# Adding the quarter turn to the cosine's table indices on GpSimd instead of VectorE

### What is the reference?

```python
def _lookup_sin_cos(theta):
    sin_t, cos_t = _lut_tables()
    idx = jnp.mod(jnp.round(theta * (LUT_SIZE / TWO_PI)), LUT_SIZE).astype(jnp.int32)
    return (sin_t[idx], cos_t[idx])
wavelength = 1.0 + jnp.abs(W)
theta = x[..., None, :] / wavelength + B_param
sin_theta, cos_theta = _lookup_sin_cos(theta)
cos_sum = jnp.sum(cos_theta * attn_cos, axis=-1)
sin_sum = jnp.sum(sin_theta * attn_sin, axis=-1)
out = jnp.einsum('bsn,dn->bsd', cos_sum, proj_cos_w) + jnp.einsum('bsn,dn->bsd', sin_sum, proj_sin_w)
return jax.nn.silu(out)
```

### What does the change do?

For each of the 256 groups the addition of 256 (a quarter of the table) to 128 x 2320 integers of 16 bits is moved from VectorE to GpSimd, with a semaphore of its own. VectorE's mask of both halves waits for it. GpSimd's addition stands at the end of the group's own tick; for groups 0 to 3 it stands after the ticks, with the GpSimd addition that ends the trig layer between the first and the second.

```diff
--- before.py
+++ after.py
@@ -78,7 +78,8 @@
 FRONT_ACT = ("h0", "x1Ta", "x1Tb", "pT", "qT0", "qT1", "qT2", "qT3", "x2Ta", "x2Tb")
 FRONT_DVE = ("bn1", "ln1", "x1", "zg0a", "zg0b", "zg1a", "zg1b", "masked", "wnew", "bnew", "h1", "bn2", "ln2", "x2")
 FRONT_POOL = ("eps1", "rstd1", "hb", "eps2", "rstd2", "h1hold")
-TRIG_DVE = tuple(f"{s}{g}" for g in range(NI) for s in ("k", "add", "and"))
+TRIG_DVE = tuple(f"{s}{g}" for g in range(NI) for s in ("k", "and"))
+TRIG_SHIFT = tuple(f"shift{g}" for g in range(NI))
 TRIG_ACT = (*(f"{s}{g}" for g in range(NI) for s in ("cos", "sin")), "csT", "silu")
 TRIG_PE = (*(f"{s}{g}" for g in range(NI) for s in ("mmcos", "mmsin")), "proj")
 TRIG_POOL = ("h2",)
@@ -314,6 +315,7 @@
         e_pe, e_dve = sem("embed_pe"), sem("embed_dve")
         f_pe, f_act, f_dve, f_pool = sem("front_pe"), sem("front_act"), sem("front_dve"), sem("front_pool")
         t_pe, t_act, t_dve, t_pool = sem("trig_pe"), sem("trig_act"), sem("trig_dve"), sem("trig_pool")
+        t_shift = sem("trig_quarter_shifted")
         b_pe, b_act, b_dve, b_pool = sem("back_pe"), sem("back_act"), sem("back_dve"), sem("back_pool")
         n_dve, n_pool = sem("norm_dve"), sem("norm_pool")
         r_pe, r_act, r_dve, r_pool = sem("route_pe"), sem("route_act"), sem("route_dve"), sem("route_pool")
@@ -535,6 +537,14 @@
                 take_waits(pool, pool_waited)
                 nc.gpsimd.tensor_copy(h1_hold[:, :, :], h1_tok[:, :, :]).then_inc(f_pool, 1)
 
+            def trig_shift(c, g):
+
+                b = g % KB
+                need(pool, t_dve, TRIG_DVE, f"k{g}", c)
+                take_waits(pool, pool_waited)
+                nc.gpsimd.tensor_scalar(kbuf[:, b, 0], kbuf[:, b, 1], float(LUT // 4), None,
+                                        ALU.add).then_inc(t_shift, 1)
+
             def trig_end(c):
                 need(pool, t_act, TRIG_ACT, "silu", c)
                 need(pool, f_pool, FRONT_POOL, "h1hold", c)
@@ -585,8 +595,15 @@
                         back(tick, i - 1)
                     if fronts:
                         front(tick, i + 1)
+                    for g in range(KB, NI):
+                        if trigs and tick == STEP_TICKS[g - KB]:
+                            trig_shift(i, g)
+                for g in range(KB):
+                    if fronts:
+                        trig_shift(i + 1, g)
+                    if trigs and g == 0:
+                        trig_end(i)
                 if trigs:
-                    trig_end(i)
                     ln(n_dve, NORM_DVE, "3", EPS, i, n_pool, NORM_POOL)
                 if fronts:
                     hold(i + 1)
@@ -785,8 +802,7 @@
 
                 b = g % KB
                 need(dve, t_dve, TRIG_DVE, f"k{g}", c)
-                v.tensor_scalar(kbuf[:, b, 0], kbuf[:, b, 1], float(LUT // 4), None, ALU.add).then_inc(t_dve, 1)
-                need(dve, t_dve, TRIG_DVE, f"add{g}", c)
+                need(dve, t_shift, TRIG_SHIFT, f"shift{g}", c)
                 v.tensor_scalar(kbuf[:, b], kbuf[:, b], LUT - 1, None, ALU.bitwise_and).then_inc(t_dve, 1)
 
             def back(tick, c):
```

### What does the profiler show before the change?

How to read it: one execution, slowest core, us unless ns; L and a number is a source line. 1 busy time by engine, 2 the same in 40 slices (tenths; PEclk the granted TensorE clock), 3 DMA queues, 4 the chain that set the end, 5 groups by cost and what they waited for, 6 DMA issues and landing times.

```text
span 3076.9 us, 57288 instructions
## 1 busy us (share of the span) xinstructions
PE 2458.1 (80%) x20869; PEld 1782.4 (58%) x20869; DVE 2099.3 (68%) x4876; ACT 1699.3 (55%) x1648; POOL 730.2 (24%) x633
## 2 busy tenths in 40 slices
PE   3678889897988888887979888979898868564776
PEld 3435656565655656564747575756566646463665
DVE  2488787777868585958686868778686866323444
ACT  0276566666656565656574756566566666121232
POOL 0012131312222121313141403132222212204333
PEclk9688989898988888888889898889898889686988
DMA  7412130303030303030302121120301000005554
GB/s 96 50 16 32 16 40 13 43 13 44 13 44 11 39 8 47 9 47 9 48 9 36 21 30 27 17 39 13 44 13 21 1 9 1 9 1 141 166 159 122
DMA packets 159189, 116.35 MB, mean 38 GB/s; under 512 B 39703, under 2 KB 149207, under 8 KB 158928
## 3 DMA queue, kind: packets, MB, share of 16 engines
q1 hardware_dynamic: 143760, 95.97, 19.8%
q0 software_dynamic: 15104, 16.57, 1.9%
q10 hardware_dynamic: 64, 0.20, 0.0%
HBM read 95.64 MB, written 17.74 MB: 37 GB/s over the span
## 4 chain that ended last, share of the span: by engine, by line
PE 53%; DVE 18%; issue 9%; ACT 6%; POOL 5%; DMA 5%; SPq 3%; DVEq 0%; POOLq 0%; ACTq 0%
PE psum L1366 10%; PE psum L1474 9%; PE psum L1457 9%; PE psum L1301 6%; DVE kbuf L780 5%; ACT trig_buf L1120 4%; POOL rstd L516 3%; DMA trig_buf<-expert_rows 3%; PE psum L1321 2%; PE psum L1488 2%; PE psum L1587 2%; DVE kbuf L788 2%; PE psum L1286 2%; DVE bn L708 2%; DMA patches<-in_x_dram 1%
## 5 line engine op out<-in xcount | busy, mean ns | idle before, releaser
L1120 ACT ACTIVATE trig_buf<-kbuf 128x2320 f32<-128x2320 int16 x512 | 1071.2, 2135 | 187.6 <-DVE kbuf L790 171.6
L1366 PE MATMUL psum<-trig_buf,trig_w 128*32 128x290 f32 x8192 | 698.4, 468 | 163.8 <-ACT trig_buf L1120 114.4
L780 DVE TENSOR_SCALAR kbuf<-x2T,lut_s,lut_b 128x580 int16<-128x580 f32 x1024 | 587.1, 635 | 49.4 <-issue 42.5
L1366 PEld LDWEIGHTS psum<-trig_buf,trig_w 128*32 128x32 f32 x8192 | 237.7, 120 | 470.6 <-ACT trig_buf L1120 191.7
L790 DVE TENSOR_SCALAR kbuf<-kbuf 128x4640 int16<-128x4640 int16 x256 | 360.9, 1410 | 9.2 <-DVE kbuf L788 0.4
L1301 PE MATMUL psum<-patches,patch_w 96*128 96x143 f32 x1024 | 262.9, 424 | 49.9 <-DMA patches<-in_x_dram 40.1
L1474 PE MATMUL psum<-qk_room,attn_room 128*73 128x145 f32 (+1 forms) x2048 | 288.4, 300 | 12.5 <-DVE qk_room L855 7.6
L513 POOL TENSOR_SCALAR ve<-mv 116x5 f32<-116x5 f32 x80 | 29.4, 368 | 1101.2 <-DVE mv L713 1101.2
L1457 PE MATMUL psum<-attn_room,qk_room 128*73 128x145 f32 (+1 forms) x2048 | 285.0, 294 | 3.0 <-POOL attn_room L564 1.8
L1474 PEld LDWEIGHTS psum<-qk_room,attn_room 128*73 128x73 f32 (+1 forms) x2048 | 266.4, 150 | 34.4 <-DVE qk_room L855 15.8
L1301 PEld LDWEIGHTS psum<-patches,patch_w 96*128 96x128 f32 x1024 | 223.7, 249 | 82.8 <-DMA patches<-in_x_dram 43.9
(11 more groups left out here) (286 smaller groups left out, 3359.2 us busy)
## 6 DMA issues: line engine op xcount, KB each, us to landing
patches<-in_x_dram SPq DMA_DIRECT2D x192, 143.0 KB, 4.4
patches<-in_x_dram SPq DMA_DIRECT2D x192, 142.3 KB, 6.0
trig_buf<-in_L_ffn_W_dram SPq DMA_DIRECT2D x88, 256.0 KB, 3.3
trig_buf<-expert_rows SPq DMA_DIRECT2D x44, 258.0 KB, 3.8
trig_buf<-in_L_ffn_b_dram SPq DMA_DIRECT2D x44, 64.0 KB, 3.4
out_dram<-attn_room,tail_ids POOLq DMA_INDIRECT x88, 4.0
expert_rows<-rows,row_index POOLq DMA_INDIRECT x80, 4.5
trig_buf<-b_cols SPq DMA_DIRECT2D x44, 2.0 KB, 3.2
```

Of the source, the lines that this page charges most:

```text
L780: i = v.tensor_scalar(kbuf[:, b, 1, j], x2T[:, :], lut_s[:, n:n + 1], lut_b[:, n:n + 1], ALU.mult, ALU.add)
L1120: a.activation(trig_buf[:, g % 2, cs], kbuf[:, g % KB, cs], ACT.Sin, bias=MINUS_PI, scale=FROM_LUT).then_inc(t_act, 1)
L1366: i = mm(acc_ps[32 * j:32 * j + 32, half, 0:HALF], trig_w[:, at:at + 32], trig_buf[:, g % 2, cs, j, HALF * half:HALF * half + HALF], start ...
```

### How fast was the old version?

| what | value |
|---|---|
| median of 3 executions | 3084.1 us (3081.94 to 3085.0) |
| span of the profiled execution | 3076.9 us |
| TensorE matmul busy | 2458.1 us (80%) |
| VectorE busy | 2099.3 us (68%) |
| ScalarE busy | 1699.3 us (55%) |
| GpSimd busy | 730.2 us (24%), 633 instructions |
| chain that ended last, by engine | PE 53%; DVE 18%; issue 9%; ACT 6%; POOL 5%; DMA 5%; SPq 3% |
| VectorE's quarter-turn addition (L788) | 256 of 859 ns, 219.9 us; 2% of the chain |
| VectorE's mask (L790) | 256 of 1410 ns, 360.9 us |
| VectorE's index computation (L780) | 1024 of 635 ns, 587.1 us; 5% of the chain |
| ScalarE's sine (L1120) waiting for the mask (L790) | 171.6 us in all |

### What was expected?

TensorE is busiest, but the chain of waits passes through VectorE's ordered list in ticks 10 to 21. Terms of 23 us a turn, 20 to 21 after overlaps, give about 320 us in 15 to 16 turns: 3405 us, range 3220 to 3600.

### Did it help?

Slower: a run takes 34.2% more time than it did.

The changed kernel takes 4140.81 us, median of 4 executions (4138.43 to 4144.31), against 3084.55 us for the kernel before (3081.94 to 3087.46): ratio 1.3417, 95% interval 1.3394 to 1.344. It is 1056 us slower, and the time lies outside the predicted range of 3220 to 3600 us. The profiled execution spans 4139.2 us.

What follows compares the result with a forecast made beforehand.

Steps and rivals of the forecast that it cites:

- the length of the addition: GpSimd's addition of 2320 columns, at 1.1 to 2.2 ns a column, was estimated at 2.6 to 5 us, likely 3.3 us.
- the upper end: The slow end of the range, 3600 us, given by an addition of 5 us.
- the indirect stores of tick 9: GpSimd's addition comes late behind its indirect stores, ending near 1577.7; VectorE, holding the mask, loses about 6 us a turn.
- the norms of ticks 12 to 14: Additions stand before norm work: about 4 us at tick 12, where TensorE waits, and 2 us at tick 14.
- the key copies of tick 18: Ticks 17 to 21: key copies (10.10 us) start behind one addition; the mask reaches ScalarE and TensorE about 8 us later.
- the key maxima of ticks 23 to 31: In ticks 23 to 28 three groups cost 1 us each; VectorE's slack hides the rest after tick 31.
- the 2 to 3 us taken off for overlaps: The terms of one turn sum to 23 us; some overlaps, so 20 to 21 us was forecast.
- the stretch after tick 31: The end of a turn, where VectorE's slack was to hide the rest of the delay.
- The other side: Additions end inside VectorE's idle time, only removed additions count (2% of the chain): about 3022 us; faster by over 0.2%: chance 0.03.

### Why was the prediction wrong in size and right in direction?

**The main cause.** The change made the kernel 1056 us slower. GpSimd's addition takes 6.07 us where VectorE's took 0.86 us on average, and VectorE's next operation, the mask of the same indices, waits for it in the same or the next tick. VectorE works through its list in order, so all behind the mask stands still too: the mask waited 1211.4 us for GpSimd in the profile after, where in the profile before it waited for no other engine. That length is the cause is shown by cutting it: with 8 of the 2320 columns added, all waits kept, the kernel took 3069.96 us (before, on that chip, 3094.66); with half of them, at 3.15 us, 3419.03 us; with all, 4140.81 us.

**The step that failed first: the length of the addition.** The prediction put 2.6 to 5 us on it, likely 3.3 us, from a GpSimd copy at 1.1 ns a column and a multiply-and-add at 2.2 ns. It measured 6074 ns, that is 2.6 ns a column, outside even the stated bounds. Half the columns took 3150 ns, and the same bytes seen as half as many 32-bit integers 3148 ns: the cost goes by element, and these two widths make no difference. In the profile after, the multiply-and-add on float columns takes 8.49 us for eight times 580, 1.8 ns a column, so an addition of one constant to integers is slower on GpSimd than that. Why wasn't tested; the conversion between integer and float is a guess.

**The step that failed with it: what each us of length costs.** The prediction put an addition of 3.3 us at 3405 us and one of 5 us at the upper end, 3600 us, that is 115 us more for each us of length. Past 3.15 us the runs show more than twice that: from 3.15 to 6.07 us of length the time rose by 731.9 us, 250 us for each us, nearly the full count of 256 additions. So the bounds on the length alone would not have saved the range: with a GpSimd power of 4.96 us in the addition's place, for which the mask waits, the kernel took 3866.96 us, a loss of 766 us where the upper end allows 516, though 4.96 us lies within the stated 2.6 to 5 us.

**What each of the two was worth.** The loss was 321 us by the prediction and 1056 us as measured. At the prediction's own 115 us for each us, the missed 2.77 us of length (6.07 less 3.3) are 318 us of these 735; the other 417 us or so are the price, 250 and not 115. From 0.24 to 3.15 us the time had risen by only 120 us for each us, which is about the rate that the prediction went on with. The profiles show what changed between the two: with half the columns 11% of the chain that ended last lies in the additions, some 376 us of the 806 us that they take; with all columns it is 26%, some 1076 of 1554.9 us. The slack that hid a part of each short addition is used up, and the chain goes through nearly all that is added: some 700 of 749 us. Among the key maxima this can be read directly: a pair of ticks took 6.71 us before, 8.04 us with an addition of 3.15 us and 10.96 us with one of 6.07 us, so 2.92 us more of length made it 2.92 us longer. The 250 us also hold what TensorE's clock costs, whose mean over the whole run went from 0.844 with half the columns to 0.778; that share wasn't measured.

**What held.** The list of places was right: the stretches around the indirect stores of tick 9, the norms of ticks 12 to 14, the key copies of tick 18 and the key maxima of ticks 23 to 31 all grew. So was the size for the length assumed: 3405 us was forecast for 3.3 us, and with half the columns, at 3.15 us, the kernel took 3419.03 us. In the main that wasn't luck: one turn grew by 20.3 us there for a forecast 20 to 21, and its stretches by 3.9, 3.3, 7.7, 3.7 and 1.8 us for forecast terms of 6, 4, 10, 3 and 0. That the 2 to 3 us taken off for overlaps, without a reason given, matched what the terms had too much is luck.

**What didn't hold place by place.** With all columns the stretch up to tick 11 grew by 21.7 us for a forecast 6, ticks 11 to 14 by 6.1 for 4, ticks 14 to 23 by 19.4 for 10, the key maxima by 12.4 for 3, and the stretch after tick 31, forecast as hidden, by 4.7. The longer addition explains the direction of these; a split of each into length and other causes wasn't measured. The other side, a faster kernel at 3022 us, would have needed an addition that ends in VectorE's idle time; with 0.24 us the kernel did get 25 us faster, so the removed work on VectorE, less the handovers, was worth something, and less than the 62 us that its 2% of the chain suggested.

**Is it the wait or the sharing of memory ports?** In the changed kernel, the wait. A GpSimd power of 4.96 us that hardly touches memory, with the mask waiting for it, lost 766 us, where a straight line between the additions of 3.15 and 6.07 us gives 778. But taking the wait away would not have saved the change. With VectorE adding for itself as before, and GpSimd adding as many columns, in two halves, on a spare buffer for which nobody waits, the kernel took 4149.85 us, since VectorE's masks stood still while GpSimd's additions ran (3567 ns on average instead of 1410). With the power there instead, 5.48 us long and with nobody waiting for it, it took 3268.74 us, and the masks took 1402 ns. Waiting and colliding are two ways to pay for the same long operation.

**The engines compared.** The Trainium skill, page "GPSIMD Engine Reference", section "Key points", calls VectorE structurally about twice as fast for elementwise work. The trace doesn't agree for this operation: 6074 ns against 859 ns, both on average, is a factor of 7, and the measurement decides.

### What carries over to other kernels?

Before an operation is moved to GpSimd, find a row of the same operation, type and shape there, or take the slowest row of its kind as the middle and not the upper end of the estimate: with 256 in series, each missed us cost 250 us once the slack was used up, and only 120 us before. A price that was read at a short length doesn't hold for a long one. Then ask where its consumer stands: a mask one tick behind on an engine with an ordered list makes the whole list wait. And an idle GpSimd (24% busy here) isn't free room, because VectorE's operations on the shared memory stood still beside additions that stream through it (masks of 3567 ns instead of 1410), even where nothing waited for them.

### What did the runs show of the hardware that was not expected?

- GpSimd's addition of a constant costs by element: 6074 ns for 2320 and 3150 ns for 1160 integers of 16 bits, 3148 ns for 1160 of 32 bits.
- An unwaited GpSimd stream lengthened VectorE's mask from 1410 to 3567 ns, its addition from 859 to 1479 ns and its index computation from 635 to 855 ns on average; a power of 5.48 us on 29 columns left them at 1402, 787 and 601 ns. A mask of 1.37 us ran from 1668.37 to 1669.74 us, wholly inside a power that ran from 1664.86 to 1669.86. So how long a GpSimd operation lasts doesn't decide whether it holds VectorE back.
- GpSimd's operations were longer side by side as well: the power took 4.96 us where VectorE waited for it and 5.48 us where VectorE worked beside it, and the addition of 1160 columns 3.15 and 3.47 us.
- In the changed kernel a VectorE operation on 40 elements with both inputs in the shared memory took 5.54 us (4.71 us on average), where it took 0.20 us before. It started 0.12 us after GpSimd's addition and ended 0.42 us before it, as these rows of the timeline show (the multiplication at L947 was L931 before):

```profile
2172.64 6.08 POOL L545 TENSOR_SCALAR kbuf<-kbuf 128x2320 int16<-128x2320 int16 x1 [8.26 <-DVE kbuf L797]
2172.76 5.54 DVE L947 TENSOR_TENSOR slots<-slots,gt_room 116x40 f32<-116x40 f32 x1
```

With the power in the addition's place the same operation took 0.21 us on average.
